# Two-layer transformer kernel: head scores 11 steps behind the row maxima instead of 13, and the stages beside them placed anew

### Which function is being tuned?

```python
x = x + _L0_attn_ref(_layernorm(x), Wq, bq, Wk, bk, Wv, bv, Wp, bp)   # 16 heads of 8, softmax
x = x + _L0_ffn_ref(_layernorm(x), weight, disha)
x = x + _L1_attn_ref(_layernorm(x), Wq, bq, Wk, bk, Wv, bv, Wc, bc)   # linear attention, elu + 1
x = x + _L1_ffn_ref(_layernorm(x), fast_b, w_fc, w_proj, u, v, gate)  # ternary weights, squared relu
...
q = heads(Wq, bq); k = heads(Wk, bk); v = heads(Wv, bv)
att = jnp.einsum('nhsd,nhtd->nhst', q, k) * SCALE
att = jax.nn.softmax(att, axis=-1)
y = jnp.einsum('nhst,nhtd->nhsd', att, v)
```

### What was edited?

`LAG` goes from 13 to 11. A group's maxima are rounded and split in the step of its last head instead of one and two steps later, and sent three steps later instead of four. Sequence 1's rows are read back in two phases (eight DMAs instead of four), the first of which needs only the high and middle parts. Chunk 3's keys go through `pv_bank` instead of a score bank, and head 0's scores wait only for the chunks whose banks they need. The mean of `v` in the low-rank preparation moves from step 11 to step 4, `centre` and `lowrank` from 10 and 12 to 12 and 14; the ternary weights are cut into 16 GpSimd stages of one instruction each, at steps 21 to 36, with the scales at 21 instead of 18.

```diff
--- before.py
+++ after.py
@@ -47,8 +47,10 @@
 SCALE = 1.0 / DK ** 0.5
 
 
-Q_SLOTS = [slice(0, 5, 2), slice(1, 4, 2), slice(5, 6)]
-K_SLOTS = [slice(3, 6), slice(1, 3), slice(0, 1)]
+Q_SLOTS = [range(0, 5, 2), range(1, 4, 2), range(5, 6)]
+K_SLOTS = [range(3, 6), range(1, 3), range(0, 1)]
+UPPER = (range(0, 4), range(2, 6))
+LOW = (range(4, 6), range(0, 2))
 GROUPS = 6
 ROWS = GROUPS * DK
 MAX_ROWS = slice(ROWS, ROWS + 4)
@@ -57,8 +59,8 @@
 GROUP = 4
 GROUPS_PER_SEQ = H // GROUP
 PROBS_RING = 16
-LAG = 13
-SEND_AFTER = (1, 2, 4)
+LAG = 11
+SEND_AFTER = (0, 0, 3)
 CHUNK = 2
 CHUNKS = PAIRS // CHUNK
 SPREAD_COLS = 2 * 3 * P
@@ -87,14 +89,14 @@
 
 
 
-BESIDE = [("high", 1), ("spread_k", 1), ("spread_q", 1), ("middle", 1), ("spread_odd", 1), ("pooled", 0), ("x_bp", 0), ("v", 0),
-          ("spread_k", 2), ("spread_q", 2), ("spread_odd", 2), ("spread_k", 3), ("spread_q", 3), ("spread_odd", 3), ("stack", 1),
-          ("centre", 0), ("lowrank", 0), ("scales", 0)]
-BESIDE_AT = (0, 1, 1, 1, 1, 2, 2, 3, 4, 5, 5, 8, 9, 9, 9, 10, 12, 18)
+BESIDE = [("high", 1), ("rest", 1), ("spread_k", 1), ("spread_q", 1), ("middle", 1), ("spread_odd", 1), ("pooled", 0), ("v", 0),
+          ("spread_k", 2), ("spread_q", 2), ("spread_odd", 2), ("low", 1), ("upper_stack", 1), ("spread_k", 3), ("spread_q", 3), ("spread_odd", 3), ("low_stack", 1),
+          ("centre", 0), ("lowrank", 0), ("x_bp", 0), ("scales", 0)] + [("tern", i) for i in range(16)]
+BESIDE_AT = (0, 1, 1, 1, 1, 1, 2, 3, 5, 5, 6, 6, 6, 8, 8, 8, 10, 12, 14, 14, 21) + tuple(range(21, 37))
 PREP = [("lowrank_means", 0), ("fc_means", 0), ("fc_raw", 0), ("fc_raw", 1), ("proj_turn", 0), ("proj_turn", 1)]
-PREP_AT = (11, 38.0, 45.5, 49.0, 51.0, 52.0)
-TAIL0_AT = (31.5, 32.5, 33.5, 34, 36, 39, 41, 43, 44, 45, 47.5, 50.5, 53.5, 53.5, 55.5, 56.5, 57.5,
-            58.5, 60, 60, 60)
+PREP_AT = (4, 37.0, 43.5, 47.0, 49.0, 50.0)
+TAIL0_AT = (31, 32, 33, 33.5, 35, 37.5, 39, 41, 42, 43, 45.5, 48.5, 51.5, 51.5, 53.5, 54.5, 55.5,
+            56.5, 58, 58, 58)
 
 
 def plan():
@@ -105,7 +107,7 @@
     last = N * H
     steps = [(None, None, [(name, n)]) for name, n in
              [("warm_up", 0), ("consts", 0), ("make_spread", 0), ("stats", 0), ("apply", 0), ("fill", 2), ("turned", 0), ("stats", 1), ("make_spread", 1),
-              ("qk", 0), ("apply", 1), ("fill", 2), ("high", 0), ("middle", 0), ("turned", 1), ("spread_first", 0), ("make_spread", 2), ("qk", 1)]]
+              ("qk", 0), ("apply", 1), ("fill", 2), ("high", 0), ("rest", 0), ("middle", 0), ("turned", 1), ("spread_first", 0), ("make_spread", 2), ("qk", 1)]]
     core = last + LAG
     timed = [(BESIDE_AT, BESIDE), (PREP_AT, PREP), (TAIL0_AT, [(name, 0) for name in TAIL[1:]])]
     for s in range(core + len(PV_AFTER) + len(TAIL)):
@@ -241,7 +243,7 @@
         q_bank = [score_bank[0][:, 0:S], pv_bank[:, 0:S]]
         k_bank = [score_bank[1][:, 0:S], turn_max_bank[:, 0:S]]
         first_bank = [[score_bank[2], max_bank[2]], [score_bank[0], score_bank[1]]]
-        spread_bank = [[score_bank[(CHUNKS - c) % RING], score_bank[(CHUNKS - 1 - c) % RING]] for c in range(CHUNKS)]
+        spread_bank = [None, [score_bank[0], score_bank[2]], [score_bank[2], score_bank[1]], [score_bank[2], pv_bank]]
 
         centre_bank = pv_bank
         lowrank_bank = pv_bank[:, 0:P]
@@ -270,7 +272,7 @@
         spread_q_mm, spread_k_mm, q_first, q_spread, k_spread = sem("spread_q_mm"), sem("spread_k_mm"), sem("q_first"), sem("q_spread"), sem("k_spread")
         q_mm, k_mm, v_mm, v_done = sem("q_mm"), sem("k_mm"), sem("v_mm"), sem("v_done")
         part_hi, part_rest, part_mid, part_lo = sem("part_hi"), sem("part_rest"), sem("part_mid"), sem("part_lo")
-        parts_out, stack_in = sem("parts_out"), sem("stack_in")
+        upper_out, low_out, stack_in = sem("upper_out"), sem("low_out"), sem("stack_in")
         ones_in = [sem(f"ones_in{n}") for n in per_seq]
         pooled_done, bias_one_done, centre_mm, centred_done = sem("pooled_done"), sem("bias_one_done"), sem("centre_mm"), sem("centred_done")
         abs_done, scale_done, half_done = sem("abs_done"), sem("scale_done"), sem("half_done")
@@ -299,8 +301,7 @@
         proj_mm, x4_done, out_done = sem("proj_mm"), sem("x4_done"), sem("out_done")
 
         PLAN = plan()
-        PART_WRITES = 2 * 3
-        STACK_READS = 4
+        STACK_READS = 8
 
         def w1c(name, width=P):
             return w1_sb[:, W1[name]:W1[name] + width]
@@ -367,30 +368,43 @@
 
             def write_parts(part):
 
-                for a, slots in enumerate((Q_SLOTS, K_SLOTS)):
+                for a in range(2):
                     sp.wait_ge((part_hi, part_mid, part_lo)[part], 2 + a + 1)
-                    dst = parts_dram[a, slots[part]].rearrange("g p s -> p g s")
+                    slots = (Q_SLOTS, K_SLOTS)[a][part]
+                    dst = parts_dram[a, slots.start:slots.stop:slots.step].rearrange("c p s -> p c s")
                     src = parts[1][:, a, part:part + 1, :].broadcast_to(dst.shape)
-                    sp.dma_start(dst, src).then_inc(parts_out, 16)
+                    sp.dma_start(dst, src).then_inc(low_out if part == 2 else upper_out, 16)
 
             def high_part(n):
                 if n == 1:
                     write_parts(0)
 
-            def lower_parts(n):
+            def middle_part(n):
                 if n == 1:
                     write_parts(1)
-                    write_parts(2)
-
-            def stack(_):
-
-                sp.wait_ge(parts_out, 16 * PART_WRITES)
-                src = parts_dram.rearrange("a g (d h j) s -> a h (g d) j s", h=2, j=PAIRS)
+
+            def low_part(_):
+                write_parts(2)
+
+            def read_rows(slots):
+
+                for half in range(2):
+                    for a, stack in enumerate((q_stack[1], k_stack[1][:, half])):
+                        first, last = slots[a].start, slots[a].stop
+                        src = parts_dram[a].rearrange("c (d h j) s -> h c d (j s)", h=2, j=PAIRS)[half, first:last]
+                        rows = slice(half * HALF + first * DK, half * HALF + last * DK)
+                        sp.dma_start(stack[rows].rearrange("p j s -> p (j s)"), src).then_inc(stack_in, 16)
+
+            def upper_stack(_):
+
+                sp.wait_ge(upper_out, 16 * 4)
                 sp.wait_ge(set_by_pool, POOL_SETS)
-                for half in range(2):
-                    rows = slice(half * HALF, half * HALF + ROWS)
-                    sp.dma_start(k_stack[1][rows, half], src[1, half]).then_inc(stack_in, 16)
-                    sp.dma_start(q_stack[1][rows], src[0, half]).then_inc(stack_in, 16)
+                read_rows(UPPER)
+
+            def low_stack(_):
+
+                sp.wait_ge(low_out, 16 * 2)
+                read_rows(LOW)
 
             def send_max(g):
 
@@ -402,7 +416,7 @@
                 sp.wait_ge(x4_done, TT * (n + 1))
                 sp.dma_start(out[n], x4[n][:, :, :]).then_inc(out_done, 16)
 
-            run_plan(stages={"high": high_part, "middle": lower_parts, "stack": stack, "send_max": send_max, "out": store})
+            run_plan(stages={"high": high_part, "middle": middle_part, "low": low_part, "upper_stack": upper_stack, "low_stack": low_stack, "send_max": send_max, "out": store})
             sp.wait_ge(out_done, 16 * N)
 
         @block.gpsimd
@@ -438,7 +452,7 @@
 
                 pool.tensor_scalar(w2c("bk1", 2 * P), w2c("bk1", 2 * P), 1.0, None, ALU.add).then_inc(bias_one_done, 1)
 
-            def scales():
+            def scales(_):
 
                 pool.wait_ge(abs_done, 2)
                 pool.tensor_scalar(row_scale[:, 0:HC], abs_sum[:, 0:HC], 1.0 / D, MIN_SCALE, ALU.mult, ALU.max).then_inc(scale_done, 1)
@@ -447,17 +461,23 @@
                 pool.tensor_scalar(half_scale[:, :], row_scale[:, :], 0.5, None, ALU.mult).then_inc(half_done, 1)
                 pool.tensor_scalar(neg_half[:, :], row_scale[:, :], -0.5, None, ALU.mult).then_inc(half_done, 1)
 
-            def ternary():
-
-                pool.wait_ge(half_done, 2)
-                for c in range(HC + 1):
-                    m, cols = (0, tile_of(c)) if c < HC else (1, slice(0, HID))
-                    src = w3_sb[:, m * HID:(m + 1) * HID][:, cols]
-                    pool.tensor_scalar(tern_pos[:, m, cols], src, half_scale[:, c:c + 1], row_scale[:, c:c + 1], ALU.is_gt, ALU.mult).then_inc(tern_signs, 1)
-                    pool.tensor_scalar(tern_neg[:, m, cols], src, neg_half[:, c:c + 1], row_scale[:, c:c + 1], ALU.is_lt, ALU.mult).then_inc(tern_signs, 1)
-                for m in range(2):
-                    pool.wait_ge(tern_signs, 2 * (HC + m))
-                    pool.tensor_tensor(tern[:, m, :], tern_pos[:, m, :], tern_neg[:, m, :], ALU.subtract).then_inc(tern_done, 1)
+            def ternary(i):
+
+                m, c = i // 8, i % 8 // 2
+                cols = tile_of(c) if m == 0 else half_of(i % 4 // 2)
+                rows = c if m == 0 else HC
```

(44 more changed lines are left out.)

### Where does the old version spend its time?

The page is one execution under the profiler, slowest core; times in us unless marked ns, Lnnn a source line. Parts: engine busy times, 40 slices in busy tenths (PEclk is TensorE's granted clock), DMA queues, the critical chain, the costliest instruction groups (busy, mean ns, idle before and its releaser), DMA issues.

```text
span 84.3 us, 2054 instructions; the slowest of 8 cores (82.2 to 84.3 us)
## 1 busy us (share of the span) xinstructions
PE 72.9 (86%) x531; PEld 46.2 (55%) x531; DVE 60.1 (71%) x188; ACT 45.7 (54%) x100; POOL 34.8 (41%) x56
## 2 busy tenths in 40 slices
PE   2997899986938999999988999999994997889970
PEld 1333477755715555554434465438772774867950
DVE  3858878999872779978877067467549989837650
ACT  0745559965853786577773958943350435220700
POOL 5963249996030001899999605820003340000000
PEclk9999999999997599999999999999999999888888
DMA  0987994642287000000000000000000000001001
GB/s 2 241 155 175 224 269 170 190 128 69 45 218 119 0 2 8 2 4 2 2 0 10 0 2 4 0 8 0 0 0 0 0 0 4 4 8 62 0 0 62
DMA packets 3451, 4.61 MB, mean 55 GB/s; under 512 B 376, under 2 KB 2712, under 8 KB 3432
## 3 DMA queue, kind: packets, MB, share of 16 engines
q1 hardware_dynamic: 3008, 3.95, 17.9%
q10 hardware_dynamic: 432, 0.53, 3.5%
HBM read 3.40 MB, written 1.05 MB: 53 GB/s over the span
## 4 chain that ended last, share of the span: by engine, by line
PE 69%; DVE 12%; issue 7%; DMA 3%; POOL 3%; ACT 1%; DVEq 0%; POOLq 0%; ACTq 0%
PE pv_bank L1061 11%; PE max_bank L1009 10%; PE score_bank L1021 10%; PE turn_max_bank L1045 3%; DMA x_sb<-x 3%; PE score_bank L940 3%; PE max_bank L888 3%; PE max_bank L1166 3%; PE max_bank L1111 2%; POOL rstd_a L431 2%; PE score_bank L1158 2%; PE pv_bank L888 1%; PE score_bank L931 1%; PE score_bank L1166 1%; DVE neg_max L746 1%
## 5 line engine op out<-in xcount | busy, mean ns | idle before, releaser
L746 DVE TENSOR_REDUCE neg_max<-max_bank 128x2 f32<-128x512 f32 x32 | 21.4, 687 | 4.8 <-PE max_bank L1009 4.6
L611 ACT ACTIVATE probs<-score_bank 128x512 f32<-128x512 f32 x32 | 18.1, 593 | 7.6 <-PE score_bank L1021 7.5
L1009 PE MATMUL max_bank<-k_stack,q_stack 128*128 128x256 bf16 x64 | 15.0, 289 | 0.3 <-DVE neg_max L746 0.3
L1021 PE MATMUL score_bank<-q_stack,k_stack 128*128 128x256 bf16 x64 | 14.7, 288 | 0.1
L1061 PE MATMUL pv_bank<-probs,v_hat 128*32 128x256 f32 x128 | 10.0, 390 | 0.2 <-issue 0.2
L1009 PEld LDWEIGHTS max_bank<-k_stack,q_stack 128*128 128x128 bf16 x64 | 6.1, 101 | 5.7 <-issue 3.8
L1069 PE MATMUL max_bank<-blank 128*128 128x512 bf16 x17 | 6.2, 522 | 1.6 <-DVE blank L651 1.6
L1021 PEld LDWEIGHTS score_bank<-q_stack,k_stack 128*128 128x128 bf16 x64 | 6.1, 103 | 2.6 <-issue 1.7
L431 POOL TENSOR_TENSOR rstd_f<-var_eps_f,half_pow 128x2 f32<-128x2 f32 x2 | 1.4, 712 | 12.4 <-DVE var_eps_f L671 12.4
L506 POOL TENSOR_SCALAR spread<-spread_base 128x768 bf16<-128x768 bf16 x2 | 4.4, 2202 | 2.8 <-DVE parts L708 2.8
L456 POOL TENSOR_SCALAR tern_pos<-w_sb,half_scale,row_scale 128x128 f32<-128x128 f32 (+1 forms) x5 | 5.3, 1054 | 0.2 <-POOL neg_half L448 0.2
(11 more groups left out here) (230 smaller groups left out, 151.3 us busy)
## 6 DMA issues: line engine op xcount, KB each, us to landing
w_sb<-w SPq DMA_DIRECT2D x1, 904.0 KB, 7.8
w_sb<-w SPq DMA_DIRECT2D x1, 512.0 KB, 8.9
qk_parts<-parts SPq DMA_DIRECT2D x2, 192.0 KB, 2.8
k_stack<-qk_parts SPq DMA_DIRECT2D x2, 192.0 KB, 4.3
q_stack<-qk_parts SPq DMA_DIRECT2D x2, 192.0 KB, 4.6
w_sb<-w ACTq DMA_DIRECT2D x1, 258.0 KB, 5.2
x_sb<-x SPq DMA_DIRECT2D x2, 128.0 KB, 3.0
xT_sb<-xT SPq DMA_DIRECT2D x1, 256.0 KB, 9.1
```

Source lines behind the costliest of these rows:

```text
L611: nc.scalar.activation(probs[:, e % PROBS_RING, :], score_bank[e % RING][:, :], ACT.Exp, scale=SCALE).then_inc(exp_done, 1)
L746: nc.vector.tensor_reduce(neg_max[:, m // GROUP, :, m % GROUP], max_bank[m % RING][:, :].rearrange("p (t s) -> p t s", t=TT), AX.X, ALU.ma ...
L1009: return nc.tensor.matmul(out_cols, q_stack[n][:, j, tile_of(t)], k_stack[n][:, half, j, :], start=True, stop=True)
L1021: return nc.tensor.matmul(score_bank[e % RING][:, tile_of(t, S)], k_stack[n][:, half, j, tile_of(t)], q_stack[n][:, j, :], start=True, sto ...
```

### How fast was the old version?

| | |
|---|---|
| time, median of 3 (all) | 87.72 us (85.94, 87.84, 87.72) |
| profiled execution: its own time / span of its slowest core | 85.89 us / 84.3 us |
| span by core, 0 to 7 | 84.3, 84.2, 82.6, 83.9, 84.3, 84.2, 82.2, 84.2 us |
| mean granted TensorE clock by core, share of full speed | 0.950, 0.951, 1.000, 0.980, 0.950, 0.949, 1.000, 0.980 |
| PE, PEld, DVE, ACT, POOL busy | 72.9, 46.2, 60.1, 45.7, 34.8 us |

### Did it help?

Change in run time: +2.1%.

| | before | after |
|---|---|---|
| time, median of 20 | 87.72 us | 87.8 us |
| ratio of the times, 95% interval | | 1.0208 (1.0167 to 1.0248): slower, by about 2%; the interval lies on both sides of 2% |
| profiled execution: its own time / span of its slowest core | 85.89 / 84.3 us | 87.59 / 86.0 us |
| span by core, 0 to 7 | 84.3, 84.2, 82.6, 83.9, 84.3, 84.2, 82.2, 84.2 us | 85.4, 85.8, 83.9, 85.9, 85.5, 85.7, 84.1, 86.0 us |

The two medians are so close because 12 of the 20 executions of before lie over 1.5% above its fastest (where the cores of such an execution are on record, at least one had a mean granted clock of 0.961 or less); the ratio, and every time named from here on, leaves out such executions and those with one die slower than the other, so that before stands at about 85.9 us and the changed kernel at about 87.7 us.

The account below looks back on a forecast made before the run. TensorE, full from 26 us, sets the pace, so earlier scores and less idling before them count. From 85.9 us: 1.6 + 1.0 us, a bit over half a chance of 1.7 us, less 0.8 us, giving 82.9 us (81.2 to 85.3).

Parts of the forecast that it names:

- The wait ahead of the low-rank product: In the fill, TensorE stands 1.58 us until 25.53 us behind the mean of v; taking that mean at step 4 removes it.
- 1 us for the shorter fill: Scores start two steps (1.76 us) earlier, but the same matmuls then share full steps; 1 us counted as gain.
- 0.8 us off for rounding and the two read phases: Some 0.8 us deducted for rounding that now waits for its own reduction and for collisions of the two read phases.
- the clock's 1.7 us: In the 4 us after the fill's idle time the granted clock is 0.57; full clock would cost about 1.7 us less.
- The strongest way to the other side: Four steps separate turn from scores; if seven later groups each waited 0.8 us, 5.6 us lost, time 87.6 us.

### Why was the prediction wrong?

The forecast was 82.9 us, faster by over 2%; measured was about 87.7 us against 85.9 us, a ratio of 1.0208 (1.0167 to 1.0248), outside the range of 81.2 to 85.3 us.

**The main cause.** The changed kernel reads the second sequence's query and key rows back from DRAM later than before. SyncE issues its DMAs in order, and the change put the low parts' two writes behind the DMA of the first group's row maxima, which goes out at 20.48 us, and the last four of now eight reads behind the second group's, at 25.25 us. On the slowest core the last read is issued at 27.33 us (22.98 us before) and lands at 29.80 us (28.17 us before). Head 16, the second sequence's first, starts 0.24 us behind that landing on every one of the eight cores, at 28.86 to 30.04 us, no earlier than before (28.52 to 29.15 us), although the scores of the first sequence start 2.9 us earlier. TensorE waits for 1.5 to 2.3 us on every core, at head 16 and on seven of the eight also just ahead of it, for the second group's maxima. With only these DMAs moved ahead of the maxima, real data and all else unchanged, the kernel took 85.2 us: 2.4 us less, and no better than 0.5 us under the kernel before on that chip (85.73 us).

**"The wait ahead of the low-rank product, 1.58 us, should go": it went, and was worth next to nothing by itself.** The prediction took the whole wait off the time. The early mean of v put alone into the kernel before gave 85.72 us against 85.73 us, one execution each: the first score came 1.4 us earlier, head 16 only 0.3 us, as did the end (81.9 against 82.2 us on cores at full clock), and the wait for the rows grew from 0.54 to 1.64 us. This is the step that failed first. The sum took the wait as lying on the path and asked only what ended it, not what the engine would wait for next. The trace of before held the answer, but not on the core that was read: its slowest core had its half clock from 26.3 to 29.7 us, which brought it to head 16 late enough to hide the gate. Core 7, at full clock up to there, shows it; its rows landed at 28.66 us:

```profile
27.34 0.27 PE L1021 MATMUL score_bank<-q_stack,k_stack 128*128 128x256 bf16 x1
27.60 0.38 PE L1045 MATMUL turn_max_bank<-ident_bf,neg_max_parts 128*4 128x128 bf16 x4
28.90 0.27 PE L1009 MATMUL max_bank<-k_stack,q_stack 128*128 128x256 bf16 x1 [0.92 <-DMA q_stack<-qk_parts]
```

**"1 us for the shorter fill", and 0.8 us off for rounding and the two read phases.** The sum had 1.6 + 1.0 - 0.8 = 1.8 us for these with the wait above. With the reads of the rows left out of both kernels, so that nothing gates head 16, the last score starts at 51.08 instead of 52.23 us, 1.1 us earlier. The direction held, the size did not. Of 2.9 us at the first score 0.9 us is left at head 16, since about 2 us of work now lies between the two that stood ahead or came later: the product that centres the weights (0.86 us), the low-rank product (0.32 us) and two more steps of 0.44 us each. TensorE's matmuls are the same 531 in both kernels, so what was to be gained was idle time alone: the 1.65 us ahead of the low-rank product, against 0.25 us more of waits for VectorE in the fill. For the second term, 1 us for two steps fewer, the traces show no idle time that went. The collision of the read phases, priced as a part of 0.8 us, was the outcome itself: the order of these DMAs costs 2.4 us. (The terms as named, with a little over half of the clock's 1.7 us, also add up to 83.2 us rather than 82.9.)

**"A bit over a half chance that the clock's 1.7 us come back": the other way.** Six of eight cores fell to 1.2 GHz between 28.7 and 30.6 us, in or behind the new idle stretch; before, four did, between 26.2 and 27.3 us. Before, the low stretch lay partly over time in which TensorE would have waited anyway and put the last score back by 0.86 us, not 1.7 us (53.63 against 52.77 us on a core without it). The 2.1 us between the spans of 84.3 and 82.2 us, which the prediction took as support, were these 0.86 us and 1.24 us behind the last score, where the slower cores were granted 0.81 from about 70.8 us on. In the changed kernel the low stretch lies over a full TensorE, and from head 16 to the last maxima a core takes 14.87 us with such a stretch of 3.4 us and 15.91 us with one of 6.8 us, against 13.29 us without. So the stretch costs 1.6 us instead of 0.9 us, and on two cores it was twice as long and cost 2.6 us. With the DMAs reordered no core fell there. At equal clock the changed kernel and the one before end within 0.2 us (84.1 and 83.9 us): the idle time took the gain, and the clock made the loss. The Trainium skill says in "TensorE: Matmul & The Clock Gate", Part 1, that a monitor sets the array's clock by how busy it has lately been. The trace agrees as far as six of eight cores go; the other two, with much the same waits, did not fall.

**"The strongest way to the other side: later groups waiting for their maxima", 87.6 us.** The prediction named as its main danger that four steps are too few between the turn of a group's maxima and the scores that need them, 0.8 us for each of seven groups. The time came out near that, by luck, as the mechanism was another. Only the second group's maxima were late, by 0.4 to 1.3 us, on seven of the eight cores, and because their DMA stood among the reads; the other six groups never waited. Without the reads no group did. (Seven times 0.8 us on top of 82.9 us would also be 88.5 us, not 87.6.)

**The rivals on VectorE.** TensorE's wait of 1.5 us for the last maxima of all, ahead of the turn of sequence 0's sums, looks like a loss of 0.8 us against before. With that turn one step later the kernel took 87.4 to 88.2 us, the same. With the rounding and splitting one and two steps later, as before the change, and the sending kept at three, it took 89.15 us: the turn of the maxima then waits up to 0.8 us six times. And with the DMAs reordered the wait of 1.5 us stood as it was, at 85.2 us.

Open: why a core falls to the half clock and its neighbour with much the same idle stretch does not.

### What carries over to other kernels?

Before a wait is counted as gain, find the next thing the engine waits for and the time at which it is ready; here a transfer that lands at 28 us or later swallowed nearly everything saved ahead of it. An engine that issues DMAs in order is a schedule of its own: a send that waits for fresh results holds back every independent write and read behind it, so place the independent ones ahead. Read a gate on a core at full clock, since a slow stretch hides it, and hold the start against the landing: a constant distance on all cores (0.24 us here) names the gate even where the list of waits names another engine.

### What did the runs show of the hardware?

- An issue of a read on SyncE mostly takes 0.42 us, but one among the reads took 1.56 us on the slowest core (22.67 us above), and again 1.57 us with the order changed. On the other cores of these two kernels it is any from the second to the fifth read, with 0.6 to 1.5 us, and on four of the sixteen none; it begins each time at about 22.2 to 22.7 us, so it goes with a time and not with one transfer. It is a part of why the slowest core's last read goes out at 27.33 us and not near 25.9 us, as on the cores without it. What holds it was not tried.
- A matmul that waited for a read's landing started 0.24 us behind it, on all eight cores of the changed kernel and on all eight of the kernel before with the early mean of v.
- Splitting four reads into eight brought the rows only a little earlier: with the best order tried the last read lands at 27.2 to 28.2 us, and with four reads at 28.0 to 28.7 us. On the slowest cores the small reads of 64 KB land in 2.4 and 2.5 us (medians), those of 192 KB in 4.3 and 4.6 us. The Trainium skill, "DMA: Bandwidth & Descriptors", section "Anatomy of one DMA — SWDGE (gpsimd) path", gives DMAs that GpSimd issues a fixed part of about 2.0 us that does not shrink with the size. The DMAs here are SyncE's, and their smallest reads, with 2.3 us at the least, lie near that. The same section says that a wait on a semaphore is taken on the issuing engine. SyncE's timeline agrees: it issues nothing from 17.62 us until the first maxima go out at 20.48 us, and the low parts' writes, which are all issued by 19.68 us where they stand ahead of the maxima, follow at 21.27 us.
